# Gating the last two expert tiles early, splitting down weights after it, and finishing both token blocks before turning them

**Profile.** One profiled execution on the slowest core, in us unless ns is written; L12 is line 12 of the kernel. 1 busy time (PEld: TensorE's weight loads), 2 busy tenths in 40 slices (PEclk: granted clock), 3 DMA queues, 4 the chain that ended last, 5 costly groups with the idle time before them and its releaser, 6 DMA issues.

```text
span 656.6 us, 10137 instructions
## 1 busy us (share of the span) xinstructions
PE 638.3 (97%) x3198; PEld 525.1 (80%) x3198; DVE 498.6 (76%) x971; ACT 411.6 (63%) x511; POOL 84.8 (13%) x118
## 2 busy tenths in 40 slices
PE   8999999999999999999999999999999999999984
PEld 6887888888888888888888667888888888888863
DVE  4557889889988899888899986666666666666655
ACT  7599898779887797878867464333333333333333
POOL 1232202221122201222021310000000000000001
PEclk9999999999999999999999999999999999999999
DMA  7123121110211111110120101111111111111101
GB/s 256 10 92 94 33 65 35 33 40 25 66 33 33 33 34 33 32 29 7 33 83 1 33 8 32 49 48 48 48 48 48 48 47 46 44 48 46 46 18 64
DMA packets 25605, 30.72 MB, mean 47 GB/s; under 512 B 7392, under 2 KB 21856, under 8 KB 25568
## 3 DMA queue, kind: packets, MB, share of 16 engines
q1 hardware_dynamic: 25008, 29.86, 15.0%
q10 hardware_dynamic: 560, 0.39, 0.2%
HBM read 29.13 MB, written 1.12 MB: 46 GB/s over the span
## 4 chain that ended last, share of the span: by engine, by line
PE 85%; DVE 7%; issue 3%; ACT 2%; POOL 1%; DMA 1%; DVEq 0%; POOLq 0%; ACTq 0%; SPq 0%
PE psum_attn L1380 62%; PE psum_attn L1651 18%; PE psum_attn L1426 4%; DVE res L1043 1%; DVE prob_sum L999 1%; ACT prob_hi L700 1%; DVE key_sum L1023 1%; DVE stats L1209 1%; DVE prob_lo L913 1%; DMA rinv_all<-rinv 1%; PE psum_attn L1376 0%; POOL rstd L575 0%; ACT k_norm L801 0%; DVE prob L1243 0%; ACT qT_hi L857 0%
## 5 line engine op out<-in xcount | busy, mean ns | idle before, releaser
L848 ACT ACTIVATE capped<-psum_attn,b 128x1024 f32<-128x1024 f32 x44 | 49.1, 1117 | 148.6 <-PE psum_attn L1380 148.6
L1248 DVE TENSOR_TENSOR qT_lo<-prob,qT_hi 128x1024 fp32r<-128x1024 f32 x43 | 52.7, 1225 | 76.5 <-ACT qT_hi L857 76.5
L1380 PE MATMUL psum_attn<-x_hi,wq_hi 128*128 128x512 f32 x244 | 100.3, 411 | 1.6 <-DVE res L1043 0.7
L1380 PE MATMUL psum_attn<-x_lo,wq_hi 128*128 128x512 f32 x244 | 95.5, 391 | 0.0
L1380 PE MATMUL psum_attn<-x_hi,wq_lo 128*128 128x512 f32 x244 | 95.3, 391 | 0.0
L668 ACT ACTIVATE capped<-psum_attn 128x1024 f32<-128x1024 f32 (+1 forms) x80 | 74.7, 933 | 7.2 <-PE psum_attn L1380 7.2
L690 ACT ACTIVATE prob<-capped 128x1024 f32<-128x1024 f32 (+1 forms) x80 | 77.5, 969 | 2.2 <-DVE prob_sum L1008 2.0
L1651 PE MATMUL psum_attn<-qT_hi,wq_hi 128*128 128x512 f32 x184 | 73.2, 398 | 3.0 <-DVE qT_lo L1248 1.6
L1651 PE MATMUL psum_attn<-qT_lo,wq_hi 128*128 128x512 f32 x184 | 72.7, 395 | 0.0
L1651 PE MATMUL psum_attn<-qT_hi,wq_lo 128*128 128x512 f32 x184 | 72.5, 394 | 0.0
L1380 PE MATMUL psum_attn<-qT_hi,kT_hi 128*128 128x512 f32 (+1 forms) x192 | 68.6, 357 | 0.8 <-ACT capped L668 0.8
(11 more groups left out here) (169 smaller groups left out, 1322.5 us busy)
## 6 DMA issues: line engine op xcount, KB each, us to landing
wq_raw<-in_w SPq DMA_DIRECT2D x92, 128.0 KB, 2.0
rinv_all<-rinv SPq DMA_DIRECT2D x18, 512.0 KB, 4.0
wq_raw<-in_wq SPq DMA_DIRECT2D x4, 512.0 KB, 4.8
wo_raw<-in_wo SPq DMA_DIRECT2D x4, 512.0 KB, 4.4
prob_sum<-in_xT SPq DMA_DIRECT2D x2, 512.0 KB, 4.5
res<-in_x SPq DMA_DIRECT2D x1, 1024.0 KB, 10.1
capped<-in_wkv SPq DMA_DIRECT2D x1, 512.0 KB, 6.7
out_x<-v_all SPq DMA_DIRECT2D x1, 512.0 KB, 2.9
```

Source lines behind the costliest of these rows:

```text
L848: nc.scalar.activation(hidden[:, s, :], slot[s], ACT.Relu, bias=bias).then_inc(relu_done.sem, 1)
L1248: nc.vector.tensor_tensor(h_lo[:, s, :], gated[:, s, :], f32(h_hi[:, s, :]), ALU.subtract).then_inc(h_split.sem, 1)
L1380: mm = nc.tensor.matmul(out, stationary, moving, start=first and j == 0, stop=final and j == len(passes) - 1, skip_group_check=True)
```

**Starting point.**

- time, median of 3 runs: 659.22 us (658.83 to 659.5)
- profiled execution, its own time: 658.4 us
- its span: 656.6 us
- PE busy: 638.3 us (97%)
- DVE busy: 498.6 us (76%)
- ACT busy: 411.6 us (63%)
- chain that ended last, by engine: PE 85%, DVE 7%, issue 3%, ACT 2%, POOL 1%, DMA 1%

**Task.**

```python
def _expert_apply(xf, w1, b1, w2, b2):
    return jnp.maximum(xf @ w1 + b1, 0.0) @ w2 + b2
...
gates = gates.at[jnp.arange(T)[:, None], topk_i].add(topk_p)

def r_body(acc, p):
    w1, b1, w2, b2, g = p
    return (acc + g[:, None] * _expert_apply(flat, w1, b1, w2, b2), None)
routed_out, _ = jax.lax.scan(r_body, jnp.zeros_like(flat), (rw1, rb1, rw2, rb2, gates.T))
return (shared_out + routed_out).reshape(B, S, d)
...
x = _layernorm(x + _L0_ffn_ref(x, ...), axis=-1)
```

**Modification.** Four things move and no arithmetic changes. In every step VectorE splits the down weights of the step and the up weights of the step two on before it gates the tile, where it split the up weights after the gating. At the end it gates tiles 44 and 45 first and then splits the down weights of step 44, takes the low part of tile 44, splits the down weights of step 45 and takes the low parts of tile 45. TensorE runs the down product of step 44 for both blocks, then that of step 45 for both, then turns both. VectorE adds the bias for both blocks before it takes the statistics of either.

```diff
--- before.py
+++ after.py
@@ -1236,7 +1236,6 @@
 
             def gate_hidden(g, step):
                 s = step % 2
-                split_w2(g, step)
                 if step == NWHOLE:
                     dve.wait_ge(gates_copied.sem, gates_copied.at(1))
                 dve.wait_ge(relu_done.sem, relu_done.value(g, routed_event(step)))
@@ -1248,9 +1247,9 @@
                 nc.vector.tensor_tensor(h_lo[:, s, :], gated[:, s, :], f32(h_hi[:, s, :]), ALU.subtract).then_inc(h_split.sem, 1)
 
             def hidden_step(g, step):
+                split_w2(g, step)
+                split_w1(g, step + 2)
                 gate_hidden(g, step)
-                if step + 2 < NSTEPS:
-                    split_w1(g, step + 2)
                 hidden_lo(g, step)
 
             def whole_lo(step, b):
@@ -1344,15 +1343,18 @@
             with dve.Fori(0, ROUNDS) as g:
                 hidden_step(g, FIRST)
                 hidden_step(g, FIRST + 1)
-            for step in range(LAST, NSTEPS - 1):
-                hidden_step(0, step)
+
+            dve.wait_ge(h_split.sem, h_split.value(0, routed_event(LAST - 2)))
+            gate_hidden(0, LAST)
             step, s = NSTEPS - 1, (NSTEPS - 1) % 2
             dve.wait_ge(relu_done.sem, relu_done.value(0, routed_event(step)))
-            dve.wait_ge(downed.sem, downed.value(0, routed_event(step - 2)))
+            dve.wait_ge(h_split.sem, h_split.value(0, routed_event(LAST - 1)))
             for b in range(NB):
                 cols = slice(b * QB, (b + 1) * QB)
                 nc.vector.tensor_tensor(gated[:, s, cols], hidden[:, s, cols], gatesT[:, cols],
                                         ALU.mult).then_inc(last_gated.sem, 1)
+            split_w2(0, LAST)
+            hidden_lo(0, LAST)
             split_w2(0, step)
             for b in range(NB):
                 cols = slice(b * QB, (b + 1) * QB)
@@ -1360,11 +1362,11 @@
                 nc.vector.tensor_tensor(h_lo[:, s, cols], gated[:, s, cols], f32(h_hi[:, s, cols]),
                                         ALU.subtract).then_inc(last_split.sem, 1)
 
-
             for b in range(NB):
                 dve.wait_ge(last_downed.sem, last_downed.value(0, DC * b))
                 nc.vector.tensor_scalar(outT[:, 0, b * QB:(b + 1) * QB], yT[0][b], shared_b2_mean[:, 0:1], None,
                                         ALU.add).then_inc(y_by_dve.sem, 1)
+            for b in range(NB):
                 statistics(1, b)
             normalise(1, result)
 
@@ -1787,14 +1789,13 @@
                 down(0, step)
 
             pe.wait_ge(h_split.sem, h_split.value(0, routed_event(NSTEPS - 2)))
-            for d in range(DC):
-                down_ahead(d, 0)
-            down_last(0)
-            for d in range(DC):
-                down_ahead(d, 1)
-            turn_result(0)
-            down_last(1)
-            turn_result(1)
+            for b in range(NB):
+                for d in range(DC):
+                    down_ahead(d, b)
+            for b in range(NB):
+                down_last(b)
+            for b in range(NB):
+                turn_result(b)
 
 
 def laid_out(inputs):
```

**Predicted.** TensorE was taken to bound the stage until the last two expert tiles, then three waits for VectorE's splits; 3.4 us less work plus 0.9 us given back made -2.5 us, hence 656.7 us, range 655.6 to 658.1.

**Effect.** The kernel needs nearly the same time, 0.39% less.

The changed kernel takes 656.62 us (median of 7 runs, 656.29 to 656.96) against 659.22 us before. The ratio is 0.9961 with a 95% interval of 0.995 to 0.9973, so it is faster by 0.4%, and the interval lies clear of no change. The profiled execution took 656.37 us, its span 654.6 us.

A forecast was written before the change was run, and what follows sets the result against it.

The forecast's parts named there:

- All three waits go: Last two expert tiles: TensorE's three waits for VectorE's splits, 0.70, 1.76 and 0.97 us start to start, should go.
- TensorE's last down product ends 4.2 us earlier: End of TensorE's work: with the waits gone and the first turning (0.79 us) moved behind, about 4.2 us earlier.
- The statistics take back part of it: After the last down product: both sets (one takes 1.88 us) now run there, the second starting only 3.4 us earlier.
- The stores meet and give back 0.9 us: Output stores at the end: two transfers 0.5 us apart now meet, and some 0.9 us of the last is given back.
- The loop should not move: Loop steps: the up split delays the gating 0.75 us, but the rounding waits for ScalarE about 1.3 us longer than that.
- the strongest way to a slower kernel: Most of 42 loop steps: no slack, TensorE waits 0.1 us per split tile, giving 660.9 us; chance of slower 0.06.

**Why the prediction was right in its time, and where its terms were off.**

**The main cause.** The kernel got 2.6 us faster (659.22 to 656.62) because VectorE's new order of gatings and splits takes away the waits of TensorE in the last expert steps. With this order alone, and TensorE's last products and turnings and the place of the statistics left as they were, the kernel took 656.2 us against 658.97 us, a ratio of 0.9959 against 0.9961 for the whole change. With the other half alone, called TensorE's order below (both blocks finished in a row, then turned, statistics at the end), it took 658.55 us, a ratio of 0.9993 with an interval that holds 1. In its trace VectorE's order alone brings the last store's issue forward by 3.37 us. A run with the up weights split late again puts 0.81 us of that on the place of the up split; the rest is left for the early gatings at the end by subtraction, as they were not run alone.

**All three waits go: right.** The prediction read 0.70, 1.76 and 0.97 us lost between matmul starts, before the up product of step 45 and the down products of steps 44 and 45, and all three are gone in the trace after. The first was tested by itself: with the up weights split after the gating again, TensorE waits 0.55 us for that split, as before the change, and the work up to the last store's issue is 0.81 us longer. The second went with VectorE's new order alone and stayed with TensorE's new order alone (1.59 us). The third is taken mostly by either half: 0.27 us of it is left with VectorE's order alone, none with TensorE's.

**TensorE's last down product ends 4.2 us earlier: too small, it is 4.6 us.** Counted in the timeline from the start of the up product of step 43, its last matmul starts at 26.55 us before and at 21.94 us after. The term left out is the restart: before the change, after each of the four interruptions (the three waits and the first turning) the second matmul starts 0.31 to 0.34 us behind the first instead of 0.23 us, 0.38 us over the four.

**The statistics take back part of it: right.** Both sets now run after the last product. They were forecast to start at 643.9 and 645.8 us and started at 643.72 and 645.60, with the second held only by the first, 1.88 us behind it. Up to the last store's issue the gain was to be 3.4 us; counted from the same up product it was 3.86, and the difference is mostly the restarts. The first set no longer hides behind a product; that is why TensorE's order, run alone, brings the last store's issue forward by 1.21 us and not by the 1.95 us that it takes off TensorE.

**The stores meet and give back 0.9 us: right in what was forecast, but not all there was.** The last store needs 3.03 us from its issue to the end of the span before the change, where the stores stand apart, and 3.94 and 3.97 us in two variants in which they are close (TensorE's order alone, and the whole change with the up weights split late), hence 0.9 us. Writing only a quarter of the first store shortened this stretch from 4.65 to 3.89 us in the changed kernel, and did nothing in the kernel before (3.01 against 3.03 us). Each is the trace of one execution; the medians, 655.51 against 656.62 us, have ratios with overlapping intervals. The Trainium skill, "DMA: Bandwidth & Descriptors", section "Issuing engines are not separate DMA queues", says that transfers started by different engines end up on the same 16 DMA engines and interleave. The trace agrees: one store of ScalarE and two of SyncE together stay near 340 GB/s, the rate that the first one has alone. The changed kernel's profile shows 1.6 us given back, though. The remaining 0.7 us goes with a single DMA engine that goes on at 24 GB/s for some 0.6 us; the prediction did not have it. With VectorE's order alone, where the stores stand apart, such an end goes with 0.65 us (3.68 against 3.03 us). The three profiles with a late engine, of seven, are the three in which an 8 KB packet of the "instruction" queue lies among the stores; in the other four it is through before them. No run moved that packet, so it is a likely cause and not a shown one.

**The sum.** In the profiled executions it is 3.86 us less work, against which stand 0.9 us for the stores that meet, 0.7 us for the late engine, and 0.24 us by which the stage began later, which makes the 2.0 us between the spans. The forecast of 2.5 us less stands beside 2.6 us in the medians. Two terms that were left out, 0.4 us of restarts and 0.7 us of the late engine, pull in opposite directions, so the closeness of 656.7 to 656.62 us is partly luck. How many of the timed runs had a late engine is not known, as only one of each kernel was profiled.

**The loop should not move: right.** Its pace is the same, 2.73 us for an up product and 2.79 us for a down product in both traces. The prediction had the gating 0.75 us later, and a slack of 1.3 us before ScalarE rounds its tile. Before the change the gating of tile 43 ends at 628.83 (627.61 plus 1.22) and its rounding starts at 630.14, a slack of 1.31 us; after it the gating ends at 629.73 (628.51 plus 1.22) and the rounding starts at 630.38, which leaves 0.65 us. The up split takes half of the slack (0.66 us), so the strongest way to a slower kernel, 0.1 us lost in each of 42 steps, did not come about.

**What stays open.** Whether TensorE's order adds anything to VectorE's: the traces say that it brings the last issue forward by 0.5 us more (28.88 against 29.37 us from the up product of step 43) and lets the stores meet, which costs 0.9 us. From that up product to the end of the span, both with a late engine, the whole change takes 33.53 us and VectorE's order alone 33.05 us, so in these two executions TensorE's order costs 0.5 us. The times, ratios of 0.9961 (0.995 to 0.9973) and 0.9959 (0.9945 to 0.9972), cannot tell the two apart. And why one DMA engine ends late in some executions: the packet of the "instruction" queue is the one candidate that the traces show, and it was not tested.

**What to carry to other kernels.**

At the end of a software-pipelined loop (one whose step works on several tiles at different stages) the loop's order of work no longer fits: what the loop did in the shadow of two products has the shadow of one. There, do first what depends on nothing that is still running (the gating), and put behind it what must wait for a buffer (the weight split). Moving hidden work (a set of statistics) to after the last product to free the bottleneck engine pays only the difference (here 1.21 us of 1.95), and when it brings two stores together, their bytes are paid at the very end (0.9 us here): look at the DMA rate between the stores first.

**What the runs showed of the hardware that was not expected.**

- After each interruption of TensorE's products, by a wait for another engine or by eight turnings, the second matmul of the new run starts 0.30 to 0.34 us behind the first, where 0.23 us is the pace. An interruption so costs about 0.1 us more than its gap.
- At the end of three of seven profiled executions one DMA engine alone goes on for 0.55 to 0.75 us at 24 to 26 GB/s, after the other engines are done. With it the last store takes 0.65 us longer where the stores stand apart (3.68 against 3.03 us).
- In those three, and in none of the other four, an 8 KB packet of the queue called "instruction" falls among the packets of the stores (651.96 us in the changed kernel, whose stores move data from 649.9 to 653.8 us; 648.04 us in the kernel before, whose stores start at 652.0). That it delays the engine is not shown.
